# Chunked attention in a fused AdaLN block: row tiles on TensorE, scan states used in place, Silu by its table, one order for each engine

### Which function is being tuned?

```python
# x: (16, 512, 256); 16 heads of d = 16; chunks of c = 64 tokens, n = 8 chunks
h = layernorm(x) * (1 + ca) + sa                     # sa .. gb: silu(c) @ wmod
q, k, v = rmsnorm(h @ Wq), rmsnorm(h @ Wk), rmsnorm(h @ Wv)
g = h @ Wg
bc = cumsum(log_sigmoid(h @ Wgt) / 16)               # inside a chunk
A = (q @ k^T) * where(tril, exp(bc_i - bc_j), 0)     # 64x64, each head and chunk
kv = (k * exp(B - bc))^T @ v                         # B = bc at the chunk's end
S_n = exp(B_n) * S_(n-1) + kv_n                      # 16x16 state of a head
o = A @ v + (q * exp(bc)) @ S_(n-1)
x = x + ga * ((silu(g) * rmsnorm(o)) @ Wo)
h = layernorm(x) * (1 + cb) + sb
x = x + gb * ffn(h)   # token shift, sigmoid(xr @ Wr) * (relu(xk @ Wk)^2 @ Wv)
```

### Which lines change?

Two chunks lie on the two 64-row halves of TensorE's rows. `scores` uses four tiles of 64 rows by 64 columns, with queries masked to groups of four heads (`q_masked`) instead of eight. The products with the states read 32x32 blocks of `state` itself (`cross`), so `state_diags` with its zeroing and its copies is gone. The values lie once on all 128 rows instead of once for each chunk. Silu is one ScalarE operation, with two table loads. The queries of both halves are placed by one set of DMAs for each element. Every engine has its own list of stages; the gates' and the second modulation's products move into the units. The diff, cut to its core:

```diff
+def stage_orders():
+    return dict(
+        sync=[
+            ("queries", 1), (("query_rows", 0), 0), ("queries", 0), (("query_rows", 0), 1), (("query_rows", 1), 0),
+            (("query_rows", 1), 1), (("attention_out", 0), 0), (("attention_out", 0), 1), ("ffn_out", 0), ("ffn_out", 1)],
...
+        tensor=[
+            ("modulate1", 0), ("decay_logits", 0), ("queries", 0), ("modulate1", 1), ("keys", 0), ("decay_logits", 1),
+            ("queries", 1), ("keys", 1), ("values", 0), ("values", 1), ("gate_products", 0), ("gate_products", 1),
+            ("key_decays", 0), ("key_tokens", 0), ("key_decays", 1), ("key_tokens", 1), ("decay_products", 0),
+            ("decay_products", 1), ("chunk_products", 0), ("second_modulation", 0), ("chunk_products", 1),
...
+            (("exponents", 0), 0), ("raw_gates", 0), (("scores", 0), 0), (("exponents", 0), 1), (("scores", 0), 1),
+            (("cross", 0), 0), (("exponents", 1), 0), (("attend", 0), 0), (("scores", 1), 0), (("cross", 0), 1),
+            (("exponents", 1), 1), (("attend", 0), 1), (("scores", 1), 1), (("cross", 1), 0), (("exponents", 2), 0),
...
-        q_diag_both, q_diag = both_in_one("q_diag", [P, HPH, T])
+        late = each("late", [P, 3, HALVES, T])
+        q_masked = each("q_masked", [P, HALVES, GROUP, T])
+        q_flat = [t.rearrange("p a v n -> p (a v) n") for t in q_masked]
         k_buf = each("k_buf", [P, HALVES, T + 1])
-        v_pairs = each("v_pairs", [P, 2, TILES, HEADS // 2, 2 * DH])
+        v_pairs = each("v_pairs", [P, TILES, HEADS // 2, 3, DH])
...
-        state_diags = sb("state_diags", [P, B, HALVES, CHUNKS - 1, P])
+        wmod_or_x1 = sb("wmod_or_x1", [P, HALVES * 6 * D])
+        query_sum = each("query_sum", [P, T])
...
-        def walk(stages):
-            for stage, e in order:
+        def walk(engine, stages):
+            for stage, e in orders[engine]:
...
+        def chunk_rows(c):
+            return slice(CHUNK * c, CHUNK * (c + 1))
+        SCORE_COLS = BANK // 2
+        def scores_of(e):
+            return banks(e, 0)[:, :, 0:SCORE_COLS]
+        def heads_of(e):
+            return banks(e, 0)[:, :, SCORE_COLS:BANK].rearrange("p c (t n) -> p t c n", t=TILES)
+        def by_tile(t):
+            return t.rearrange("p (t c n) -> p t c n", t=TILES, c=2)
+        def head_squares(e):
+            return bank(e, 3)
...
-            for c, parity in PAIR_PLACES:
-                copy(v_pairs[e][pair_rows(c, parity), c, tiles, :, parity * DH:(parity + 1) * DH],
-                     v[pair_rows(c, 0), :, :, parity, :]).then_inc(done, 1)
+            for parity in range(2):
+                copy(v_pairs[e][:, tiles, :, 2 * parity, :], v[:, :, :, parity, :]).then_inc(done, 1)
...
-            zero_by_dma(v_pairs[1][:].rearrange("p c t h e -> p (c t h e)").rearrange("p (r n) -> p r n", n=BANK),
-                        v_zeroed[1])
-            sp.wait_ge(w_rest, 4)
-            zero_by_dma(q_diag[1], q_zeroed[1])
-            def values(e):
+            zero_by_dma(q_flat[0], q_zeroed[0])
+            def queries(e):
                 if e == B - 1:
-                    sp.wait_ge(mod_product, 2)
-                    sp.wait_ge(gate_product, 1)
-                    zero_by_dma(state_diags[:].rearrange("p b a n m -> p (b a n m)").rearrange(
-                        "p (r n) -> p r n", n=BANK), state_zeroed)
-            def queries(e):
-                if e == B - 1:
-                    for n in range(B):
-                        sp.wait_ge(q_zeroed[n], 16 if n else 1)
-                        sp.wait_ge(qT_ready[n], 1)
-                    place_queries(0, slice(0, T))
-            def place_queries(half, cols):
+                    sp.wait_ge(w_rest, 4)
+                    zero_by_dma(q_flat[1], q_zeroed[1])
+                sp.wait_ge(q_zeroed[e], 16)
+                sp.wait_ge(qT_ready[e], 1)
                 for h in range(HPH):
                     rows = slice(DH * h, DH * (h + 1))
-                    sp.dma_start(q_diag_both[rows, :, h, cols], late_both[rows, :, 2, half, cols]).then_inc(q_placed, 16)
-            def scores(e, u):
-                if u in LAST_TILES and e == B - 1:
-                    for n in range(B):
-                        sp.wait_ge(scores_ready[n], 2 * u + 2)
-                    n = LAST_TILES.index(u)
-                    if n:
-                        sp.wait_ge(q_placed, 16 * HPH * (n + 1))
-                    place_queries(1, slice((LAST_TILES[n - 1] + 1) * P if n else 0, (u + 1) * P))
+                    sp.dma_start(q_masked[e][rows, :, h % GROUP, :], qT[e][rows]).then_inc(q_placed[e], 16)
...
+            def silu_table(_):
+                a.preload_act_table_set("silu_and_others")
+            def exp_table(_):
+                a.preload_act_table_set("natural_log_exp_and_others")
...
-                a.activation(g_copy[e], banks(e, 2), ACT.Copy).then_inc(gcopy_ready[e], 1)
+                a.activation(g_copy[e], banks(e, 2), ACT.Silu).then_inc(gcopy_ready[e], 1)
...
-            def chunk_states(e, step):
-                if step < 2:
-                    return
-                act.wait_ge(state_step[e], 2)
-                act.wait_ge(state_zeroed, 16)
-                for q in (0, 1):
-                    for half in range(HALVES):
-                        place_states(lambda out, src: a.activation(out, src, ACT.Copy), e, q, slice(half, half + 1)).then_inc(
-                            sdiag_act[e], 1)
...
-            def silu_exp(e, half):
-                act.wait_ge(silu_step[e], 4 * half + 1)
-                a.activation(silu_log[e], silu_log[e], ACT.Exp, scale=-1.0).then_inc(silu_step[e], 1)
-            def silu_log_of(e, half):
-                act.wait_ge(silu_step[e], 4 * half + 2)
-                a.activation(silu_log[e], silu_log[e], ACT.Ln, bias=one[:]).then_inc(silu_step[e], 1)
-            def silu_gate(e, half):
-                act.wait_ge(glog_ready[e], half + 1)
-                a.activation(g_log[e][:, half], g_log[e][:, half], ACT.Exp).then_inc(silu_step[e], 1)
...
-                for c in range(2):
-                    cols = slice(c * UNIT // 2, (c + 1) * UNIT // 2)
-                    a.activation(probs[e][:, u % 2, cols], bank(e, 2)[:, cols], ACT.Exp, scale=1.0 / GATE_NORM,
-                                 bias=kv_scale_log[e][:, c, t:t + 1]).then_inc(decay_ready[e], 1)
+                a.activation(probs[e][:, u % 2, :], bank(e, 2), ACT.Exp, scale=1.0 / GATE_NORM,
+                             bias=kv_scale_log[e][:, t:t + 1]).then_inc(decay_ready[e], 1)
...
-                            n = half * CHUNKS + 2 * t
-                            last = mm(bank(e, 1)[32 * q:32 * q + 32, n * 32:(n + 2) * 32],
-                                      k_dec[e][:, t, half * P + 32 * q:half * P + 32 * q + 32],
-                                      v_pairs[e][:, :, t, half * PAIRS + q, :],
-                                      start=True, stop=True)
+                            for c in range(2):
+                                last = mm(bank(e, c)[32 * q:32 * q + 32, n * 32:(n + 1) * 32],
+                                          k_dec[e][chunk_rows(c), t, half * P + 32 * q:half * P + 32 * q + 32],
+                                          v_pairs[e][chunk_rows(c), t, half * PAIRS + q, 0::2, :],
+                                          start=True, stop=True)
...
-                for c, parity in PAIR_PLACES:
+                    pe.wait_ge(decay_ready[e], u)
+                for c in range(2):
                     cols = chunk_cols(t, c)
-                    last = mm(pair_scores(e, 2, c, parity), arg_lhs[e][:, cols],
-                              arg_rhs[:, half * HPH + parity:(half + 1) * HPH:2, cols], start=True, stop=True)
+                    last = mm(bank(e, 2)[chunk_rows(c), :].rearrange("p (h n) -> p h n", h=HPH), arg_lhs[e][:, cols],
+                              arg_rhs[:, half * HPH:(half + 1) * HPH, cols], start=True, stop=True)
...
-                if half:
-                    pe.wait_ge(q_placed, 16 * HPH * (2 + sum(t > last for last in LAST_TILES)))
-                for c, parity in PAIR_PLACES:
+                for c in range(2):
                     cols = chunk_cols(t, c)
-                    last = mm(pair_scores(e, 0, c, parity), kT[e][:, half, cols],
-                              q_diag[e][:, parity::2, cols], start=True, stop=True)
+                    for r in range(2):
+                        last = mm(bank(e, r)[chunk_rows(c), 0:SCORE_COLS].rearrange("p (h n) -> p h n", h=GROUP),
+                                  kT[e][chunk_rows(r), half, cols], q_masked[e][chunk_rows(r), half, :, cols],
+                                  start=True, stop=True)
                 last.then_inc(scores_ready[e], 1)
-            def attend(e, u):
+            def place(e, t, q, c):
+                first = SCORE_COLS + t * CHUNK
+                return bank(e, c)[32 * q:32 * q + 32, first:first + CHUNK]
```

(115 more changed lines are left out.)

192 lines of the change are left out of this document (106 added, 86 removed).

### Where does the old version spend its time?

The page is one execution under the profiler, slowest core; times in us unless marked ns, Lnnn a source line. Parts: engine busy times, 40 slices in busy tenths (PEclk is TensorE's granted clock), DMA queues, the critical chain, the costliest instruction groups (busy, mean ns, idle before and its releaser), DMA issues.

```text
span 147.7 us, 3769 instructions; the slowest of 8 cores (144.9 to 147.7 us)
## 1 busy us (share of the span) xinstructions
PE 122.6 (83%) x1239; PEld 85.9 (58%) x1239; DVE 107.3 (73%) x220; ACT 92.7 (63%) x183; POOL 35.8 (24%) x61
## 2 busy tenths in 40 slices
PE   0996499989996698963749999899989977999980
PEld 0363288866895577541336666564657733757970
DVE  5463876239997978899965679961547999699472
ACT  5995147997697858778552989946472162746500
POOL 6655100000000000049970069260000030020060
PEclk9999659995999779999555999999999999999997
DMA  2889995000693616900000201100072000000026
GB/s 59 140 264 307 288 321 190 8 2 0 190 306 94 108 36 199 300 13 2 0 4 18 57 13 40 32 0 4 0 215 76 0 0 0 0 4 0 2 71 213
DMA packets 11443, 13.21 MB, mean 89 GB/s; under 512 B 1984, under 2 KB 8224, under 8 KB 11424
## 3 DMA queue, kind: packets, MB, share of 16 engines
q1 hardware_dynamic: 11424, 12.97, 31.0%
HBM read 5.79 MB, written 1.05 MB: 46 GB/s over the span
## 4 chain that ended last, share of the span: by engine, by line
PE 46%; DMA 18%; DVE 13%; SPq 8%; issue 7%; ACT 5%; DVEq 1%; ACTq 0%
PE ps L1047 8%; PE ps L1100 7%; DMA x_buf<-in_L_attn_x 6%; DMA q_diag<-chunk_decay 6%; DMA state_diags<-chunk_decay 6%; PE ps L1139 5%; PE ps L865 4%; PE ps L1067 3%; SPq L488 3%; PE ps L916 3%; SPq L512 3%; PE ps L1111 3%; PE ps L1090 2%; DVE state_diags L413 2%; PE ps L1031 2%
## 5 line engine op out<-in xcount | busy, mean ns | idle before, releaser
L1047 PE MATMUL ps<-q_diag,k_buf 128*64 128x256 f32 x128 | 19.0, 424 | 0.0
L1396 DVE TENSOR_TENSOR x_buf<-ps,x_buf 128x512 f32<-128x512 f32 x16 | 10.8, 687 | 6.8 <-PE ps L1047 4.8
L603 POOL TENSOR_TENSOR h_buf<-late,h_buf 128x512 f32<-128x512 f32 x2 | 2.9, 1450 | 49.0 <-ACT chunk_decay L744 49.0
L1067 PE MATMUL ps<-x_buf,v_pairs 128*32 128x64 f32 x256 | 8.9, 241 | 6.0 <-DVE x_buf L1396 3.5
L852 PE MATMUL ps<-chunk_keep 128*128 128x512 bf16 x35 | 10.9, 470 | 3.5 <-DVE chunk_keep L1176 3.5
L780 ACT ACTIVATE x_buf<-ps,kv_scale_log 128x256 f32<-128x256 f32 x32 | 12.5, 478 | 0.7 <-PE ps L1031 0.6
L1067 PEld LDWEIGHTS ps<-x_buf,v_pairs 128*32 128x32 f32 x256 | 5.8, 118 | 11.2 <-issue 11.2
L1047 PEld LDWEIGHTS ps<-q_diag,k_buf 128*64 128x64 f32 x128 | 8.7, 148 | 4.3 <-issue 1.3
L642 ACT ACTIVATE arg_rhs<-mask_rhs,head_bias 128x512 bf16<-128x512 bf16 x16 | 10.4, 710 | 0.0
L399 POOL TENSOR_TENSOR q_diag<-k_buf 128x512 f32<-128x512 f32 x2 | 2.7, 1326 | 27.7 <-ACT k_buf L807 27.7
L852 PEld LDWEIGHTS ps<-chunk_keep 128*128 128x128 bf16 x35 | 3.9, 114 | 8.6 <-issue 6.5
(11 more groups left out here) (194 smaller groups left out, 336.1 us busy)
## 6 DMA issues: line engine op xcount, KB each, us to landing
q_diag<-chunk_decay SPq DMA_DIRECT2D x1, 2048.0 KB, 8.7
state_diags<-chunk_decay SPq DMA_DIRECT2D x1, 1792.0 KB, 8.3
state_diags<-in_L_wmod SPq DMA_DIRECT2D x4, 256.0 KB, 7.5
v_pairs<-chunk_decay SPq DMA_DIRECT2D x1, 1024.0 KB, 8.3
state_diags<-in_L_attn_x SPq DMA_DIRECT2D x2, 512.0 KB, 5.0
out<-k_buf SPq DMA_DIRECT2D x3, 256.0 KB, 2.9
x_buf<-in_L_attn_x SPq DMA_DIRECT2D x2, 256.0 KB, 4.0
x_buf<-in_L_attn_x SPq DMA_DIRECT2D x1, 512.0 KB, 9.4
```

The source lines that it names most:

```text
L1047: last = mm(pair_scores(e, 0, c, parity), kT[e][:, half, cols], q_diag[e][:, parity::2, cols], start=True, stop=True)
L1067: last = mm(heads_of(e, half)[32 * q:32 * q + 32, cols], v_pairs[e][:, c, t, half * PAIRS + q, :], probs[e][:, u % 2, first:first + CHUNK] ...
L1396: v.tensor_tensor(part, bank(e, 0), part, ALU.mult).then_inc(probs_ready[e], 1)
```

### How long did it take before?

| what | us |
|---|---|
| time, median of 3 runs | 148.7 (148.68 to 148.72) |
| profiled execution's own time | 149.25 |
| its span on the slowest core | 147.7 |
| spans of the 8 cores | 144.9 to 147.7 |
| TensorE (PE) busy | 122.6 (83%) |
| VectorE (DVE) busy | 107.3 (73%) |
| ScalarE (ACT) busy | 92.7 (63%) |
| GpSimd (POOL) busy | 35.8 (24%) |

### What did the forecast say?

The prediction took preparation of block-diagonal operands to bound the kernel ahead of the units, and TensorE to pace the units. It summed 148.7 - 11 (earlier start) - 5 (units) = 132.7, said 133 us, between 126 and 142.

### Did it help?

Faster: a run takes 4.3% less time than it did.

The kernel after takes 142.0 us (141.8 to 143.7) where the kernel before takes 148.7; the ratio is 0.957 (95% interval 0.949 to 0.966). The span of the profiled slowest core falls from 147.7 to 140.3 us.

The account below looks back on a forecast made before the run.

Parts of the forecast that it names:

- the pace of the units: In the units: shorter scores less what other work gives back, counted as 5 us saved.
- the earlier start of the units: Ahead of the units: without the second zeroing and state copies they start near 65 us, 11 us earlier.
- The second zeroing: Ahead of the units: the zeroing of state_diags leaves the path, saving 8.3 us of queue time.
- The copies: Ahead of the units: VectorE's copies into state_diags and their waits go, saving about 3 us.
- 8 us off scores: In the units: with row tiles fully overlapping, 16 scores fall from 1.02 to about 0.5 us each.
- gave 3 back: In the units: moved-in gates' and modulation products (about 2 us) and a less hidden chain to attend leave 5 us.
- The stages behind the units: Behind 107 us: these stages stay at about 41 us.
- The 26: Length of the units after the change: 31 us less the 5 us gain.
- the 31: Length of the units before, from the attend after the last state copy (75.8 us) to 106.9 us.
- The rival: In the units: row tiles don't overlap and TensorE's clock stays reduced; units some 45 us, time about 152; chance 0.07 slower.

Follow-up runs that it names:

- A first common list: Kernel after, with the tensor, vector, scalar and GpSimd engines on one common list of stages adapted from the kernel before: 1.004 of the kernel before.

### Why was the prediction wrong?

The prediction said 133 us (126 to 142); the kernel took 142.0, against 148.7 before. The direction was right; the size was missed. Two things made the miss: loads of x that the change let run in the middle of the units, which cost 5.4 us and had no term, and a gain in the pace of the units that was counted at 5 us and came to 1.5. The reason given for the earlier start of the units was not the one that made it either.

**What made the kernel faster.** Against the one list that it was compared with, mostly that each engine walks its own list of stages. With the loads of x for the residual put behind the units, the new operations took 0.921 of the kernel before on their own lists, and 0.979 (0.971 to 0.988) with the compute engines on one common list: 0.058 of the 0.079 gained goes with the order, the remaining 0.021 with the work taken out, whose parts no run separates. On the slowest cores the common list cost 7.9 us: 3.9 in the units, 2.4 behind them, most of it at a lower granted clock, and 1.6 ahead of them. The 3.9 us belong to where that list put the gates' chain, and a better common list wasn't tried, so 0.058 is what order gave against this list, not a bound for every one; against a better list the work taken out may be the larger share. A first common list, with the early loads, took 1.004. The prediction had no term for the order.

**The start of the units.** The prediction let the first attend start at 75.8 us before, behind the last copy into state_diags, and 11 us earlier after, near 65, by the zeroing and the copies that are gone. The start after, 65.6 us, agrees by luck. The copy that ended at 75.8 us was the second element's. The first element's attend started at 70.7 us, so the gain was 5.1 us. The second zeroing, counted at 8.3 us, was hardly a cost: ScalarE waited 0.67 us for it. The copies, counted at 3 us with their waits, are borne out: VectorE copied states for 2.39 us ahead of the multiply for which the first attend waited. After, the removed waits were replaced by the issue of 22 DMAs on one queue, and by 3.19 us of the gates' products, which the prediction had put into the units; placing the first element's queries during the second one's zeroing moved the start another 2.3 us forward and the ratio to 0.934. The step that failed is reading a chain that ran through the second element as if it were the start of all units.

**The pace of the units.** The prediction took 8 us off scores, by four tiles instead of two, and gave 3 back. Scores did nearly as it said, 1.02 us to 0.59 at the full clock, where it said 0.5. But the same unit holds more and smaller matmuls: attend with the products with the states (cross) went from 0.59 to 0.79 us and the exponents from about 0.26 to 0.34 for an element. A unit of both elements went from 3.63 to 3.44 us, 1.5 us over eight units. The failed step is that the other products of a unit were taken to cost nothing more when they were cut anew, those with values and states into 64- and 32-row tiles. The cost isn't mainly the change of shape: with half as many changes the unit took 3.43 us. The Trainium skill's page "TensorEngine Tiling (Array Packing)", in "Key Properties", says that a change of tiling mode drains TensorE. No cost of it shows in this sum, in which scores and exponents fell by 0.22 us and cross grew by 0.20. What does set the time of the small products stays open.

**The loads of x, missed altogether.** The change also lets the two 512 KB loads of x run in the middle of the units instead of behind them: their buffer was that of state_diags, free after the last attend, and is now that of the modulation's weights, free after the gates' products. They were issued at 71.5 and 72.5 us. At 76.9 us TensorE then stood 3.06 us, and the clock granted behind the stop was the lower level (0.50) from 79.7 to 86.5 us, with scores at 1.06 us instead of 0.59. All eight cores stopped there, and on six the clock fell behind the stop; on the two where it stayed full the units took 32.7 us, on the others 34.3 to 36.2. With the loads behind the units the stop was 0.66 us, the clock full, the units 31.0 us long instead of 36.2, and the ratio 0.921 instead of 0.957: 0.036 of 148.7 us is 5.4 us. At that ratio the time would be 137.0 us, inside the range. That the loads cause the stop is shown by this run. The stop fits TensorE waiting for its own instructions: a 16 KB packet of them that starts at 75.6 us with the loads late, ahead of the stop, starts beside the loads only at 77.4 us, 0.6 us into the stop, and on all eight cores TensorE goes on 2.3 to 3.0 us after the packet's start. The Trainium skill's page "Runtime: NRT & Kernel Launch", in "Instruction fetch mechanics", says that the sequencer streams its instructions by its own DMA queue in blocks of that size, at a cost that is "mostly hidden". If the packet is what TensorE waited for, that cost was not hidden here, beside 0.98 MB of loads. That TensorE waited for this packet, and not for something else about the loads, is read from these times; no run moved the packet alone.

**The stages behind the units.** Said to stay at about 41 us; they took 38.5. With the loads late and the old order put back there alone the ratio rose by 0.012, about 1.8 us, and the slowest core took 41.3 us there; on the cores that kept the full clock it was 39.8. So the own order gave about 1.3 us at the same clock, and the rest of the 41.3 goes with a granted clock of 0.81.

**The sum, on the slowest core's span.** The prediction's parts were 65 to the first attend, 26 for the units and 41 behind them; measured were 65.6, 36.2 and 38.5. The miss is in the units: 5.2 us (36.2 - 31.0) for the loads of x, and 5.0 us (31.0 - 26) that were left without them. The 26 were 31 less 5, and the 31 were counted from the second element's first attend. With the loads late this stretch took 29.4 us: it fell by 1.6 us, near the 1.5 of the pace, instead of 5. The other 1.6 us lie between the first element's first attend and the second's, which the 31 left out.

**The rival.** A slower kernel was to come from row tiles that don't overlap and a clock that stays low. Scores at 0.59 us says that they overlap; the lower clock came, but behind the stop, and went with it: with the loads late the granted clock was 1.00 from 64.4 us to 128 us. Before, it was 0.50 from 70.4 to 80.6 us, in the first units. What the full clock in the first units gave is part of the gain, and no run separates it.

### What carries over to other kernels?

A change of order moves DMAs too: ask of every transfer that moved what else it will run beside, the instruction stream included, and keep bulk loads out of a stretch of many small matmuls. A chain of waits names what ended last; ask which element's start it describes, and how long anything stood for each step, before its whole length is counted as a gain. When products are cut into smaller tiles, price all products of the loop by their starts in the trace, not only the one that shrinks.

### What did the runs show of the hardware that was not expected?

With two loads of 512 KB in flight TensorE stopped for 3.06 us, against 0.66 us without them, though it needed none of their data, and ran at the lower clock for 6.8 us behind the stop; the packet of its instructions had started 0.6 us after the stop began. Eight products by 32x32 tiles took 0.40 us, about 50 ns each, where sixteen by 128x32 tiles took 0.59, about 37 ns each: a quarter of the rows made the single product no cheaper.
